# An expert stage's output projections, made two steps at a time instead of one

## The chip, the cores and the metric

The kernel runs on the eight cores of one Trainium2 chip. Each core has four images of 16 x 16 pixels with 64 channels, and works alone: nothing passes between the cores. The metric is the device time of the slowest core, in microseconds (us). A core has five engines with queues of their own: PE (TensorE, matmuls), DVE (VectorE), ACT (ScalarE), POOL (GpSimd) and SP (SyncE, which issues the DMAs). Each works through its own list in order and waits on semaphores for the others.

## The reference

What is computed, cut to what matters here:

```
x = x + conv_part(layernorm(x))              # covariance pooling, Newton iteration, two 3x3 convs, a gate
t = x as tokens                              # 1024 tokens of 64 channels on each core
n = layernorm(t)
d = top-2 softmax weights of n @ gate_w + gate_b       # 16 experts, two weights per token
hidden_e = silu(n @ w1_e) * (n @ w2_e)       # each expert: 64 -> 128
t = t + sum over e of d_e * (hidden_e @ w3_e)          # 128 -> 64
```

All 16 experts are computed for every token, and the weights d are zero for all but two.

## The kernel before

The two image pairs of a core are the two halves q = 0, 1 of the work, 512 tokens each. A step n = 0 to 15 does two experts for one half: n = 8q + k does experts 2k and 2k + 1 for half q. The first 33 us or so hold the loading of the weights, the convolution part and the gate of the first half; the gate of the second half is done beside steps 0 to 5 (the "late" stages).

What a step consists of, with its lines:

- `expand(n)` on PE: for each of the two experts e = 0, 1 four matmuls (L768, L769), high and low part of w1 into bank e, high and low part of w2 into bank 2 + e. There is one bank for each, so the expansion of step n for e waits until the product of step n - 1 for the same e has been made.
- the silu on ACT (L414), from bank e into `s_buf`.
- `hidden(n, e)` on DVE, here called the product (L585): `s_buf` times the bank of w2, into `g_buf`.
- `project(n)` on PE (L781): two products of 512 tokens through w3, each into one half of the partitions of bank 4 or 5 (n even or odd). The profile shows four matmuls for it. It waits for both products of step n, and for the weighing of step n - 2, which empties the bank.
- `weigh(n)` on DVE (L598): the projection times the tokens' weights `disp`, into one of four buffers `t_buf`.
- `accumulate(n)` on POOL (L332, L335): adds `t_buf` to the running sum `acc`. It is done for all steps but the last two.

The weights `disp` go through memory. A transpose on PE in step 1 (second half: step 7) and a copy on ACT are followed by a write to memory, and by reads that spread each expert's row over 64 partitions, in three parts: the first for weigh(0), the second for weigh(1) and weigh(2), the third for the rest of the half.

The order on each engine is written out by hand. PE does expand(n) and then project(n - 1). DVE does both products of step n, the late stages of that step, and then one weighing: weigh(n - 2) up to step 8, and weigh(n - 1) from step 8 on, so step 8 has two. Late stages on PE are the transposes of the tokens (L723, step 3) and the logits (L733, step 4). The sums of the first half are transposed (L790) in step 12.

The end on PE is: expand(15), project(14), half of the first L801 (which bring the running sum of steps 8 to 13 into other banks, and so wait for accumulate(13)), project(15), the other half, and then the L801 that add the weighed steps 14 and 15. DVE adds the result to x (L613), and a DMA writes it out.

Of the kernel before, what the change touches and what calls it, by code (L numbers as in the profile page):

```python
# [23 lines left out]
P = 128  # L24
PAIRS = B // 2
J = 2 * HW // P
TOK = J * P
M = HW
HALF = P // 2
EP = E // 2  # L30
# [6 lines left out]
DISPATCH_PARTS = ((slice(0, 1), slice(1, 3), slice(3, EP)),) * PAIRS  # L37
LAST_BANKS = (6, 0, 1, 2)
T_BUFS = 4
EPS_C, EPS_T = 1e-6, 1e-5  # L40


# [20 lines left out]

WARM_AFTER = {("POOLED", 1): 6, ("CONV1", 1): 1, ("TOKENS", 0): 2}
AT_DISPATCH = (1, 7)
AT_UNTRANSPOSE, AT_FINISH = 4, 6


# [6 lines left out]
def build(nc, x, conv_w1, conv_b1, conv_w2, conv_b2, gate_w, gate_b, ffn_w1, ffn_w2, ffn_w3, out):  # L75
# [6 lines left out]
    with ExitStack() as ctx:  # L82
        def sb(name, shape, dt=F32):
            return ctx.enter_context(nc.sbuf_tensor(name, shape, dt))

        def sem(name):
            return ctx.enter_context(nc.semaphore(name))
# [13 lines left out]
        w3 = sb("w3", [HID, E, C])  # L101
# [59 lines left out]
        disp = sb("disp", [P, PAIRS, EP, TOK])  # L161

        s_buf = sb("s_buf", [P, 2, TOK])
        g_buf = sb("g_buf", [P, 2, 2, TOK])
        t_buf = sb("t_buf", [P, T_BUFS, TOK])
        acc = sb("acc", [P, PAIRS, TOK])
        o_buf = sb("o_buf", [P, PAIRS, J * C])
# [2 lines left out]
        ps_h1, ps_h2, ps_y, ps_r = bank[0:2], bank[2:4], bank[4:6], bank[7]  # L170
# [39 lines left out]
        h1_made, h2_made, silu_done, hidden_made = sem("h1_made"), sem("h2_made"), sem("silu_done"), sem("hidden_made")  # L210
        y_made, weighed, accumulated, acc_T = sem("y_made"), sem("weighed"), sem("accumulated"), sem("acc_T")
# [75 lines left out]
        def _(pool):  # L287
# [40 lines left out]
            def accumulate(n):  # L328
                q, k = divmod(n, EP)
                pool.wait_ge(weighed, n + 1)  # L330
                if k == 1:
                    nc.gpsimd.tensor_tensor(acc[:, q, :], t_buf[:, (n - 1) % T_BUFS, :], t_buf[:, n % T_BUFS, :], ALU.add).then_inc(accumulated, 1)  # L332
                elif k > 1:
                    pool.wait_ge(accumulated, q * (EP - 1) + k - 1)
                    nc.gpsimd.tensor_tensor(acc[:, q, :], acc[:, q, :], t_buf[:, n % T_BUFS, :], ALU.add).then_inc(accumulated, 1)  # L335

# [9 lines left out]
        def _(act):  # L346
# [56 lines left out]
            def keep_dispatch(q):  # L403
                act.wait_ge(dispatch_T, q + 1)
                nc.scalar.activation(dT[:, q, :], dispatch_psum, ACT.Copy).then_inc(dT_kept, 1)

            def silu(n):
                for e in range(2):
# [5 lines left out]
                    nc.scalar.activation(s_buf[:, e, :], ps_h1[e][:, :], ACT.Silu).then_inc(silu_done, 1)  # L414
                    if e == 0 and n in AT_DISPATCH:
                        keep_dispatch(AT_DISPATCH.index(n))

# [11 lines left out]
        def _(dve):  # L429
# [148 lines left out]
            def hidden(n, e):  # L578
                done = 2 * n + e
                dve.wait_ge(silu_done, done + 1)  # L580
                dve.wait_ge(h2_made, done + 1)

                if e == 0 and n >= 2:
                    dve.wait_ge(y_made, n - 1)
                nc.vector.tensor_tensor(g_buf[:, n % 2, e, :], s_buf[:, e, :], ps_h2[e][:, :], ALU.mult).then_inc(hidden_made, 1)  # L585

            def weigh(n):
                q, k = divmod(n, EP)
                for own, arrived in zip(DISPATCH_PARTS[q], disp_in[q]):
                    if k == own.start:  # L590
                        for e in range(2):
                            dve.wait_ge(arrived[e], 16)
                dve.wait_ge(y_made, n + 1)

                if n >= T_BUFS:
                    before, kb = divmod(n - T_BUFS, EP)
                    dve.wait_ge(accumulated, before * (EP - 1) + max(1, kb))
                nc.vector.tensor_tensor(t_buf[:, n % T_BUFS, :], ps_y[n % 2][:, :], disp[:, q, k, :], ALU.mult).then_inc(weighed, 1)  # L598

            def finish(q, part):  # L600
                accT = ps_r[:, :].rearrange("p (j e c) -> p j e c", j=J, c=C)
                if part == 0:
                    dve.wait_ge(acc_T, q + 1)
                    nc.vector.tensor_tensor(by_token(o_buf, q), accT[:, :, 0, :], by_token(xs, q), ALU.add).then_inc(o_half, 1)
                else:
                    dve.wait_ge(o_half, q + 1)
                    nc.vector.tensor_tensor(by_token(o_buf, q), accT[:, :, 1, :], by_token(o_buf, q), ALU.add).then_inc(o_made, 1)
# [12 lines left out]
            for n in range(STEPS):  # L620
                for e in range(2):
                    hidden(n, e)
                for stage, c in late:
                    if LATE[stage] == n:
                        stage_of(stage, c)

                if 2 <= n <= EP:
                    weigh(n - 2)
                if n >= EP:
                    weigh(n - 1)  # L630
                if AT_FINISH <= n - EP < AT_FINISH + 2:
                    finish(0, n - EP - AT_FINISH)
            weigh(STEPS - 1)
# [3 lines left out]
        def _(pe):  # L637
# [107 lines left out]
            def transpose_dispatch(q):  # L745
                pe.wait_ge(dispatch_made, q + 1)
                if q:

                    pe.wait_ge(xst_left, PAIRS)
                else:  # L750

                    pe.wait_ge(conv1_kept, PAIRS)
                nc.tensor.transpose(dispatch_psum, dtok[:, q, :, :].rearrange("p e j -> p (e j)"), ident[:]).then_inc(dispatch_T, 1)

            def expand(n):
                q, k = divmod(n, EP)
                for e in range(2):
                    i = 2 * k + e

                    if q == 0 and i % W_EXPERTS == 0:  # L760
                        pe.wait_ge(w_split, 2 * (i // W_EXPERTS + 1))
                    if n:
                        pe.wait_ge(hidden_made, 2 * n + e - 1)
                    elif e:

                        pe.wait_ge(logits_kept, 1)
                    for to, high, low, made in ((ps_h1, w1h, w1l, h1_made), (ps_h2, w2h, w2l, h2_made)):
                        nc.tensor.matmul(to[e][:, :], high[:, i, :], xst[:, q, :], start=True, stop=False)  # L768
                        nc.tensor.matmul(to[e][:, :], low[:, i, :], xst[:, q, :], start=False, stop=True).then_inc(made, 1)  # L769
                    if e == 0 and n in AT_DISPATCH:  # L770
                        transpose_dispatch(AT_DISPATCH.index(n))

            def project(n):
                pe.wait_ge(hidden_made, 2 * n + 2)
                if n >= 2:
                    pe.wait_ge(weighed, n - 1)
                elif n == 0:

                    pe.wait_ge(tanh_made, PAIRS)
                for e, part in enumerate(halves):  # L780
                    last = nc.tensor.matmul(ps_y[n % 2][part, :], w3[:, 2 * (n % EP) + e, :], g_buf[:, n % 2, e, :], start=True, stop=True)  # L781
                last.then_inc(y_made, 1)

            def untranspose(q):

                pe.wait_ge(accumulated, (q + 1) * (EP - 1))

                pe.wait_ge(logits_kept, PAIRS)
                for j in range(J):
                    last = nc.tensor.transpose(ps_r[:, j * P:(j + 1) * P], acc[:, q, j * P:(j + 1) * P], ident[:])  # L790
                last.then_inc(acc_T, 1)
# [18 lines left out]
            for n in range(STEPS):  # L810
                if n == 0:
                    pe.wait_ge(xst_left, 1)
                    pe.wait_ge(xst_right, 1)
                expand(n)
                if n == 1:
                    pe.wait_ge(w3_in, 16)
                if n:
                    project(n - 1)
                for stage, c in late:
                    if LATE[stage] == n:  # L820
                        stage_of(stage, c)
                if n - EP == AT_UNTRANSPOSE:
                    untranspose(0)

            pe.wait_ge(dT_kept, PAIRS)
            pe.wait_ge(hidden_made, 2 * STEPS - 1)
            untranspose_last(0, range(J // 2))
            project(STEPS - 1)
            untranspose_last(0, range(J // 2, J))
            for part in range(1, 1 + LAST_STEPS):  # L830
# [26 lines left out]
```

## Time and profile before

| | |
|---|---|
| median of 3 runs | 93.91 us (93.84 to 94.26) |
| profiled execution, first to last instruction of the slowest core (core 0) | 92.2 us |
| spans of the other cores | 89.5 to 92.1 us |
| PE busy | 76.5 us (83%) |
| DVE busy | 58.8 us (64%) |
| ACT busy | 33.0 us (36%) |
| POOL busy | 35.0 us (38%) |
| L781, 64 matmuls on PE | 17.3 us |
| L768 and L769, 128 matmuls on PE | 54.7 us |
| L585, 32 products on DVE | 21.7 us |
| L598, 16 weighings on DVE | 10.9 us |

The times are those of the slowest of eight cores. The profiled execution is given as a span; the timed runs have 1.7 us more than this span (93.91 - 92.2), for what lies before the first and after the last instruction. Busy PE counts overlapping matmuls once, and a matmul's end includes the time in which the next one already runs; the distance from start to start tells more than the length. The chain of work that ended last is to 60% on PE.

### The profile page before, as it was taken

Reading aid. Unit: us, or ns where it says so; the run is one execution under the profiler, and the core shown is the slowest. Engines: PE = TensorE matmul, PEld = TensorE weight load, DVE = VectorE, ACT = ScalarE, POOL = GpSimd, SP = SyncE. Lnnn points to the kernel's source line nnn. Section 1 sums busy time; section 2 is a strip of 40 time slices with the busy share of each in tenths; the row PEclk is TensorE's granted clock in tenths of the full one; section 3 lists DMA queues with packets and bytes.
Section 4 is the critical chain, followed back from the end, with each engine's and each line's share of the span. In section 5 each row is a group of like instructions: output and inputs, shape, how many; then the busy total and the mean of one; then the engine's idle time right before and its main releaser. Section 6 shows DMA issues by size and latency. Waiting matters only on the chain.

```text
span 92.2 us, 1364 instructions; the slowest of 8 cores (89.5 to 92.2 us)
## 1 busy us (share of the span) xinstructions
PE 76.5 (83%) x395; PEld 46.7 (51%) x395; DVE 58.8 (64%) x194; ACT 33.0 (36%) x84; POOL 35.0 (38%) x60
## 2 busy tenths in 40 slices
PE   0059456490999999999995999999999999999990
PEld 0016144370985687744561744654475447445480
DVE  5777244159356757887736699558756865677650
ACT  6031153981311505435542235622552253335000
POOL 5145070999905003050003257732911355145000
PEclk9999999999999999999999999999999999999999
DMA  2599991182000000003399920005599920000011
GB/s 48 155 218 212 214 182 29 19 190 40 7 0 0 4 0 0 0 14 114 48 270 209 220 56 7 0 14 81 106 279 199 213 39 0 0 0 0 0 57 57
DMA packets 10135, 7.60 MB, mean 83 GB/s; under 512 B 3344, under 2 KB 8080, under 8 KB 10128
## 3 DMA queue, kind: packets, MB, share of 16 engines
q1 hardware_dynamic: 10128, 7.52, 38.7%
q8 instruction: 3, 0.05, 0.2%
q14 instruction: 4, 0.03, 0.1%
HBM read 7.19 MB, written 0.33 MB: 82 GB/s over the span
## 4 chain that ended last, share of the span: by engine, by line
PE 60%; DMA 19%; SPq 7%; DVE 5%; ACT 3%; issue 2%; ACTq 0%; DVEq 0%
PE bank L768 16%; PE bank L781 14%; PE bank L769 14%; DMA w_raw<-in_L_ffn_w 10%; DMA disp<-dispatch 7%; PE bank L640 5%; PE bank L743 5%; SPq L260 4%; PE bank L801 3%; DMA dispatch<-dT 2%; SPq L279 2%; ACT w1h L401 2%; PE bank L733 1%; DVE gw_parts L447 1%; DVE gw_parts L445 1%
## 5 line engine op out<-in xcount | busy, mean ns | idle before, releaser
L414 ACT ACTIVATE s_buf<-bank 128x512 f32<-128x512 f32 x32 | 19.1, 598 | 27.3 <-PE bank L769 27.3
L585 DVE TENSOR_TENSOR g_buf<-s_buf,bank 128x512 f32<-128x512 f32 x32 | 21.7, 685 | 9.3 <-ACT s_buf L414 8.5
L781 PE MATMUL bank<-g_buf,w 128*64 128x512 f32 x64 | 17.3, 617 | 0.9 <-DVE t_buf L598 0.9
L335 POOL TENSOR_TENSOR acc<-acc,t_buf 128x512 f32<-128x512 f32 x10 | 12.9, 1286 | 13.3 <-DVE t_buf L598 12.9
L768 PE MATMUL bank<-xst,w1h 128*128 128x512 f32 x32 | 15.1, 470 | 0.0
L598 DVE TENSOR_TENSOR t_buf<-bank,disp 128x512 f32<-128x512 f32 x16 | 10.9, 688 | 4.2 <-PE bank L781 1.9
L768 PE MATMUL bank<-xst,w2h 128*128 128x512 f32 x32 | 13.3, 417 | 0.0
L769 PE MATMUL bank<-xst,w1l 128*128 128x512 f32 x32 | 13.3, 416 | 0.0
L769 PE MATMUL bank<-xst,w2l 128*128 128x512 f32 x32 | 13.0, 407 | 0.0
L768 PEld LDWEIGHTS bank<-xst,w1h 128*128 128x128 f32 x32 | 6.4, 200 | 10.0 <-DVE g_buf L585 7.3
L332 POOL TENSOR_TENSOR acc<-t_buf 128x512 f32<-128x512 f32 x2 | 2.6, 1280 | 13.5 <-DVE t_buf L598 13.5
L768 PEld LDWEIGHTS bank<-xst,w2h 128*128 128x128 f32 x32 | 6.4, 201 | 1.6
L769 PEld LDWEIGHTS bank<-xst,w2l 128*128 128x128 f32 x32 | 6.4, 201 | 1.6
L769 PEld LDWEIGHTS bank<-xst,w1l 128*128 128x128 f32 x32 | 6.5, 202 | 0.8
L781 PEld LDWEIGHTS bank<-g_buf,w 128*64 128x64 f32 x64 | 3.2, 134 | 6.5 <-issue 6.1
L649 PE MATMUL bank<-ident,xn 128*128 128x128 f32 x4 | 1.7, 463 | 5.6 <-DVE xn L469 5.5
L326 POOL TENSOR_TENSOR w1l<-w_raw,w1h 128x512 fp32r<-128x512 f32 x4 | 5.1, 1267 | 3.4 <-ACT w1h L401 3.4
L326 POOL TENSOR_TENSOR w2l<-w_raw,w2h 128x512 fp32r<-128x512 f32 x4 | 5.1, 1268 | 2.5 <-ACT w2h L401 2.5
L311 POOL TENSOR_TENSOR rstd<-spread,minus_half 128x2 f32<-128x2 f32 x4 | 2.8, 720 | 5.7 <-DVE spread L460 5.7
L743 PE MATMUL bank<-w1h 128*128 128x512 f32 x9 | 4.9, 679 | 0.0
L512 DVE SCALAR_TENSOR_TENSOR cT<-bank,eye 128x64 f32<-128x64 f32 x6 | 1.3, 225 | 4.7 <-PE bank L640 4.6
L303 POOL TENSOR_TENSOR rstd<-spread,minus_half 128x2 f32<-128x2 f32 x4 | 2.8, 708 | 3.6 <-DVE spread L460 3.6
(118 smaller groups left out, 95.6 us busy)
## 6 DMA issues: line engine op xcount, KB each, us to landing
disp<-dispatch SPq DMA_DIRECT2D x4, 640.0 KB, 10.0
w_raw<-in_L_ffn_w SPq DMA_DIRECT2D x4, 512.0 KB, 9.1
disp<-dispatch SPq DMA_DIRECT2D x4, 256.0 KB, 6.2
w<-in_L_ffn_w SPq DMA_DIRECT2D x1, 512.0 KB, 5.5
disp<-dispatch SPq DMA_DIRECT2D x4, 128.0 KB, 3.6
xs<-in_x SPq DMA_DIRECT2D x2, 128.0 KB, 2.3
out<-o_buf SPq DMA_DIRECT2D x2, 128.0 KB, 1.8
cw<-in_L_conv_w SPq DMA_DIRECT2D x4, 16.0 KB, 4.1
```

The source lines that it names most:

```text
L260: sp.dma_start(raw[part, :, :], w.rearrange("e c h -> c e h")).then_inc(arrived[h], 16)
L303: nc.gpsimd.tensor_tensor(rstd[:, c, own], spread[:, c, own], minus_half[:, own], ALU.pow).then_inc(rstd_made, 1)
L326: nc.gpsimd.tensor_tensor(low[:, part, :], raw[:, part, :], high[:, part, :].bitcast(F32), ALU.subtract).then_inc(w_split, 1)
L335: nc.gpsimd.tensor_tensor(acc[:, q, :], acc[:, q, :], t_buf[:, n % T_BUFS, :], ALU.add).then_inc(accumulated, 1)
L414: nc.scalar.activation(s_buf[:, e, :], ps_h1[e][:, :], ACT.Silu).then_inc(silu_done, 1)
L585: nc.vector.tensor_tensor(g_buf[:, n % 2, e, :], s_buf[:, e, :], ps_h2[e][:, :], ALU.mult).then_inc(hidden_made, 1)
L598: nc.vector.tensor_tensor(t_buf[:, n % T_BUFS, :], ps_y[n % 2][:, :], disp[:, q, k, :], ALU.mult).then_inc(weighed, 1)
L640: last = nc.tensor.matmul(to[image, :], left[image, :], right[image, :], start=start, stop=stop)
L743: nc.tensor.matmul(bank[3][:, 0:W_EXPERTS * HID], w1h[:, 0, :], w1h[:, parts[0], :].rearrange("p e h -> p (e h)"), start=True, stop=True)
L768: nc.tensor.matmul(to[e][:, :], high[:, i, :], xst[:, q, :], start=True, stop=False)
L769: nc.tensor.matmul(to[e][:, :], low[:, i, :], xst[:, q, :], start=False, stop=True).then_inc(made, 1)
L781: last = nc.tensor.matmul(ps_y[n % 2][part, :], w3[:, 2 * (n % EP) + e, :], g_buf[:, n % 2, e, :], start=True, stop=True)
```

## The change

`g_buf` has four buffers instead of two. PE does project(n - 2) and project(n - 1) together behind expand(n) in every odd step n from 3 on, project(0) still behind expand(1), and project(15) still at the end. DVE takes the weighings from a table: for each step it gives the weighings that stand behind that step's products and late stages. POOL, ACT and SP keep their lists.

```
+G_BUFS = 4
...
+WEIGHED_AT = {2: (0,), 4: (1, 2), 6: (3, 4), 8: (5, 6), 9: (7, 8), 11: (9, 10), 13: (11, 12), 15: (13, 14)}
...
-        g_buf = sb("g_buf", [P, 2, 2, TOK])
+        g_buf = sb("g_buf", [P, G_BUFS, 2, TOK])
...
-                if e == 0 and n >= 2:
-                    dve.wait_ge(y_made, n - 1)
-                nc.vector.tensor_tensor(g_buf[:, n % 2, e, :], s_buf[:, e, :], ps_h2[e][:, :], ALU.mult).then_inc(hidden_made, 1)
+                if e == 0 and n >= G_BUFS:
+                    dve.wait_ge(y_made, n - G_BUFS + 1)
+                nc.vector.tensor_tensor(g_buf[:, n % G_BUFS, e, :], s_buf[:, e, :], ps_h2[e][:, :], ALU.mult).then_inc(hidden_made, 1)
...
-                if 2 <= n <= EP:
-                    weigh(n - 2)
-                if n >= EP:
-                    weigh(n - 1)
+                for m in WEIGHED_AT.get(n, ()):
+                    weigh(m)
...
-                    last = nc.tensor.matmul(ps_y[n % 2][part, :], w3[:, 2 * (n % EP) + e, :], g_buf[:, n % 2, e, :], start=True, stop=True)
+                    last = nc.tensor.matmul(ps_y[n % 2][part, :], w3[:, 2 * (n % EP) + e, :], g_buf[:, n % G_BUFS, e, :], start=True, stop=True)
...
-                if n:
+                if n == 1:
+                    project(0)
+                elif n % 2:
+                    project(n - 2)
                     project(n - 1)
```

PE around the logits (L733) of step 4, with what stands ahead of them, in the program before: the last rows of step 4's expansion (L768, L769), project(3), the logits, and the beginning of step 5's expansion.

```order
L768 MATMUL bank<-xst,w2h 128x512
L769 MATMUL bank<-xst,w2l 128x512
L781 MATMUL bank<-g_buf,w 64x512 x2
L733 MATMUL bank<-gw_parts,xst 128x32 x4
L768 MATMUL bank<-xst,w1h 128x512
```

The same place in the changed program, to the end of step 5 (L768 and L769 keep their lines there, and so does L781).

```order
L733 MATMUL bank<-gw_parts,xst 128x32 x4
L768 MATMUL bank<-xst,w1h 128x512
L769 MATMUL bank<-xst,w1l 128x512
L768 MATMUL bank<-xst,w2h 128x512
L769 MATMUL bank<-xst,w2l 128x512
L768 MATMUL bank<-xst,w1h 128x512
L769 MATMUL bank<-xst,w1l 128x512
L768 MATMUL bank<-xst,w2h 128x512
L769 MATMUL bank<-xst,w2l 128x512
L781 MATMUL bank<-g_buf,w 64x512 x4
```

Project(3) has moved from ahead of the logits to behind step 5's expansion, where project(4) follows it.

DVE from step 13 to the end, in the program before: each pair of products (L585) has one weighing (L598) behind it, with the two additions of the first half's result (L604, L607) after those of steps 14 and 15.

```order
L585 TENSOR_TENSOR g_buf<-s_buf,bank 128x512 x2
L598 TENSOR_TENSOR t_buf<-bank,disp 128x512
L585 TENSOR_TENSOR g_buf<-s_buf,bank 128x512 x2
L598 TENSOR_TENSOR t_buf<-bank,disp 128x512
L604 TENSOR_TENSOR o_buf<-bank,xs 128x256
L585 TENSOR_TENSOR g_buf<-s_buf,bank 128x512 x2
L598 TENSOR_TENSOR t_buf<-bank,disp 128x512
L607 TENSOR_TENSOR o_buf<-bank,o_buf 128x256
L598 TENSOR_TENSOR t_buf<-bank,disp 128x512
```

The same stretch in the changed program, where the products have L587, the weighings L600, and the additions L606 and L609.

```order
L587 TENSOR_TENSOR g_buf<-s_buf,bank 128x512 x2
L600 TENSOR_TENSOR t_buf<-bank,disp 128x512 x2
L587 TENSOR_TENSOR g_buf<-s_buf,bank 128x512 x2
L606 TENSOR_TENSOR o_buf<-bank,xs 128x256
L587 TENSOR_TENSOR g_buf<-s_buf,bank 128x512 x2
L600 TENSOR_TENSOR t_buf<-bank,disp 128x512 x2
L609 TENSOR_TENSOR o_buf<-bank,o_buf 128x256
L600 TENSOR_TENSOR t_buf<-bank,disp 128x512
```

Weigh(13) has moved from step 14 to step 15, where it stands with weigh(14) behind the last two products.

PE from the last expansion to the end, before: project(14), two of the first four L801, project(15), the other L801.

```order
L769 MATMUL bank<-xst,w2l 128x512
L781 MATMUL bank<-g_buf,w 64x512 x2
L801 MATMUL bank<-eye,acc 128x64 x2
L781 MATMUL bank<-g_buf,w 64x512 x2
L801 MATMUL bank<-eye,acc 128x64 x2
L801 MATMUL bank<-eye,t_buf 128x64 x8
```

And in the changed program:

```order
L769 MATMUL bank<-xst,w2l 128x512
L781 MATMUL bank<-g_buf,w 64x512 x4
L801 MATMUL bank<-eye,acc 128x64 x2
L781 MATMUL bank<-g_buf,w 64x512 x2
L801 MATMUL bank<-eye,acc 128x64 x2
L801 MATMUL bank<-eye,t_buf 128x64 x8
```

Project(13), which stood behind step 14's expansion, has come behind step 15's, ahead of project(14); what follows is in the same order.

## Rows read from the trace of the kernel before

**Rows 1.** Spans and mean granted TensorE clock of the two latest cores.

```profile
core 0: 92.2 us, clock 1.000
...
core 7: 92.1 us, clock 1.000
```

**Rows 2.** Timeline, PE of core 0, one step: start us, length us, engine, line, [idle before].

```profile
71.99 1.08 PE L781 MATMUL bank<-g_buf,w 128*64 128x512 f32 x4
73.00 0.50 PE L768 MATMUL bank<-xst,w1h 128*128 128x512 f32 x1
73.34 0.40 PE L769 MATMUL bank<-xst,w1l 128*128 128x512 f32 x1
...
74.04 0.40 PE L768 MATMUL bank<-xst,w1h 128*128 128x512 f32 x1
...
75.06 1.08 PE L781 MATMUL bank<-g_buf,w 128*64 128x512 f32 x4
```

**Rows 3.** Timeline, PE of core 0, the two halves of one projection.

```profile
62.79 0.65 PE L781 MATMUL bank<-g_buf,w 128*64 128x512 f32 x2
63.27 0.60 PE L781 MATMUL bank<-g_buf,w 128*64 128x512 f32 x2
63.80 0.50 PE L768 MATMUL bank<-xst,w1h 128*128 128x512 f32 x1
```

**Rows 4.** Timeline, DVE of core 0, in the step of rows 2.

```profile
73.12 0.69 DVE L598 TENSOR_TENSOR t_buf<-bank,disp 128x512 f32<-128x512 f32 x1 [0.17 <-PE bank L781]
...
74.40 0.69 DVE L585 TENSOR_TENSOR g_buf<-s_buf,bank 128x512 f32<-128x512 f32 x1 [0.59 <-ACT s_buf L414]
...
75.33 0.69 DVE L585 TENSOR_TENSOR g_buf<-s_buf,bank 128x512 f32<-128x512 f32 x1 [0.24 <-ACT s_buf L414]
```

**Rows 5.** Timeline of core 2, where step 1's expansion waits for a product.

```profile
35.24 0.68 DVE L585 TENSOR_TENSOR g_buf<-s_buf,bank 128x512 f32<-128x512 f32 x1
...
35.98 0.50 PE L768 MATMUL bank<-xst,w1h 128*128 128x512 f32 x1
```

**Rows 6.** Timeline of core 0, DVE and PE, at the second part of the dispatch.

```profile
49.13 0.69 DVE L598 TENSOR_TENSOR t_buf<-bank,disp 128x512 f32<-128x512 f32 x1 [1.56 <-DMA disp<-dispatch]
49.73 1.28 DVE L585 TENSOR_TENSOR g_buf<-s_buf,bank 128x512 f32<-128x512 f32 x2
...
49.97 1.08 PE L781 MATMUL bank<-g_buf,w 128*64 128x512 f32 x4 [0.93 <-DVE t_buf L598]
```

**Rows 7.** Timeline of core 7, PE and DVE, steps 3 to 6.

```profile
46.45 1.08 PE L781 MATMUL bank<-g_buf,w 128*64 128x512 f32 x4 [0.89 <-DVE t_buf L598]
...
49.86 1.08 PE L781 MATMUL bank<-g_buf,w 128*64 128x512 f32 x4
...
51.33 0.48 PE L768 MATMUL bank<-xst,w1h 128*128 128x512 f32 x1
...
54.39 0.50 PE L768 MATMUL bank<-xst,w1h 128*128 128x512 f32 x1
...
50.13 0.69 DVE L585 TENSOR_TENSOR g_buf<-s_buf,bank 128x512 f32<-128x512 f32 x1 [0.24 <-ACT s_buf L414]
51.59 0.23 DVE L555 TENSOR_TENSOR lg_high<-bank,gb 128x64 f32<-128x64 f32 x1 [0.77 <-PE bank L733]
...
52.43 0.67 DVE L598 TENSOR_TENSOR t_buf<-bank,disp 128x512 f32<-128x512 f32 x1
```

**Rows 8.** Timeline of core 0, from step 14 to the first L801.

```profile
79.53 0.50 PE L768 MATMUL bank<-xst,w1h 128*128 128x512 f32 x1
...
82.71 0.69 DVE L598 TENSOR_TENSOR t_buf<-bank,disp 128x512 f32<-128x512 f32 x1 [0.17 <-PE bank L781]
...
83.48 1.29 POOL L335 TENSOR_TENSOR acc<-acc,t_buf 128x512 f32<-128x512 f32 x1 [1.77 <-DVE t_buf L598]
...
85.66 0.66 PE L801 MATMUL bank<-eye,acc 128*128 128x64 f32 x4
```

**Rows 9.** Busy time of the engines in the stretch behind rows 6, core 0.

```profile
49.97:60.00 10.03, 10.03 (x43) 5.54 (x45) 8.12 (x29) 4.05 (x8) 5.98 (x7) 1.00 0.39 80
```

## The prediction, made before the changed kernel ran

> **What bounds the kernel now.** I read four views in this order. First the spans of the cores: core 0 (92.2 us, the profiled page) and core 7 (92.1) end last, both at a granted clock of 1.000 [rows 1]. The time is that of the slowest core, so both are followed. Then one expert step in the timeline of PE [rows 2]: from one projection (L781) to the next 3.07 us pass, without an idle note. The four L781 take 1.01 (71.99 to 73.00), the first matmul of the next expansion holds PE for 0.34 instead of the 0.233 that the later ones keep (73.34 to 74.04 is three of them), and from 73.34 to 75.06 lie seven such spacings (1.63) and 0.09 more ahead of the projection. So a step is 1.87 for eight expansion matmuls, 1.01 for the projection, and about 0.20 for going into L781 and out of it. From step 5 on PE sets the pace. Then DVE beside it [rows 4]: the first product (L585) starts 1.40 after the expansion's first L768 (73.00 to 74.40) and takes 0.69. That product releases the next step's expansion, so it is due 2.09 after the start, and in the kernel before it is asked for only 3.07 after it: 1 us of slack. Last the dispatch: core 0 waits 0.93 on PE for weigh(1), which waited for its DMA [rows 6]; core 7 waits 0.89 for weigh(0) [rows 7].
>
> **The change, part by part.** The projections of two steps now follow each other, so every odd step has both and every even step from 2 on has none.
>
> *Transitions.* One going in and out of L781 per pair goes, 0.20. Inside one projection the second pair of L781 starts 0.48 after the first and the next instruction 0.53 after that [rows 3]. Two projections in a row are thus taken as 3 x 0.48 + 0.53 = 1.97; the bound above is 2 x 1.01 = 2.02, the one below four times 0.48, 1.92.
>
> *What is late next.* With no projection between them, PE reaches the second expansion of a pair 0.34 + 7 x 0.233 = 1.97 after the first began. Its first matmul needs bank 0 free, so the first product of the step before must have ended: 1.40 + 0.69 = 2.09 [rows 4]. How long PE takes to wake is seen on core 2, where PE did wait for L585: 35.24 + 0.68 = 35.92, and L768 at 35.98, so 0.06 [rows 5]. The second expansion starts at 2.15, not 1.97, and after a wait its first matmul is again a slow one (0.34): it ends at 2.15 + 1.97 = 4.12. The second half is not late: the other product starts 0.93 after the first (74.40 to 75.33), ends at 3.02, and PE asks for it at 2.15 + 0.34 + 0.70 = 3.19. A pair is then 4.12 + 0.09 + 1.97 = 6.18 against 2 x 3.07 = 6.14: **+0.04, taken as +0.05**, with bounds -0.01 (1.92) and +0.09 (2.02). The transition saved is spent on the wait and the restart. Pairs 6/7, 8/9 and 10/11 are of this kind: +0.15. In pair 12/13 the transposes of the first half's sums (L790) now stand between the two expansions and cover the wait: 1.97 + 0.09 + 0.41 + 1.97 + 0.09 + 1.97 = 6.50, where 0.41 is the time they held PE before, worked out as the excess of the old pair, 79.53 - 73.00 = 6.53 [rows 2, 8], over 6.14, which is 0.39, rounded up for a way in. That is -0.03.
>
> *Start of the steps (2 to 5).* Project(2) still waits for weigh(0), behind the same expansions; project(1) only moves between them. So core 7's wait ends at 46.45 as before. Now expansion 5 goes ahead of project(3), and this fills a wait for weigh(1), but DVE now does weigh(1) behind both products of step 4 and the logits' three kinds of instruction. On core 7: expansion 4 ends at 49.86 - 0.09 = 49.77, the logits hold PE 51.33 - 49.86 - 1.01 = 0.46, expansion 5 takes 1.97, PE asks for project(3) at 52.29. DVE: last product of step 4 at 50.13, the next instruction 0.60 later (instructions of this size follow each other so: 49.13 to 49.73 [rows 6]), logits and maxima 52.43 - 51.59 = 0.84, so weigh(1) runs from 51.57 to 52.26; PE wakes 0.15 later (core 0: 49.13 + 0.69 = 49.82, L781 at 49.97 [rows 6]): 52.41. Then 1.97: expansion 6 at 54.38, where it was (54.39 [rows 7]). **Nothing on core 7.** Core 0 is spared its wait of 0.93 for the second part of the dispatch, which lands at 49.1 [rows 6], while DVE now comes to weigh(1) only near 50.7 (core 7's 51.57 less the 0.89 that core 0 does not wait at weigh(0)); with the rest as on core 7 this is **-0.9** there.
>
> *g_buf with four buffers.* The wait of a product for the projection four steps back is always long met; no instruction is added. Cost nothing: if it were late, the products would be, and they have no other cover. No DMA is added or moved on SP's queue. The second dispatch's transpose stands at the same place of step 7, about 1 us earlier since project(5) is now behind it; its landing was no wait before, and isn't now.
>
> *The end.* Here the change costs most. Weigh(13), then POOL's accumulate(13), then the first L801 on PE hang together. Before, project(13) stood behind expansion 14, so the sum was ready while expansion 15 ran: weigh(13) at 82.71, POOL at 83.48 for 1.29, that is until 84.77, and L801 at 85.66 found it done 0.89 earlier [rows 8]. Now project(13) stands behind expansion 15. Counted from expansion 14's start: projection at 4.12 + 0.09 = 4.21; weigh 1.13 after a projection's start (71.99 to 73.12 [rows 2, 4]) at 5.34; 0.69 to 6.03; POOL 0.08 later (82.71 + 0.69 = 83.40 to 83.48) at 6.11; 1.29 to 7.40; PE awake at 7.46 (bound above 7.55, with 0.15). Before it was 85.66 - 79.53 = 6.13. **+1.33.** PE itself is free at 6.18, so it idles 1.28. Queued behind that L801 are project(15), whose products are ready by then, and through it weigh(15), the rest of L801 and the output, all on the path to the end; none of it runs meanwhile, as the program has the L801 first. Bounds: +1.2 (1.92 for the projections leaves POOL's chain as it is; only the wait before expansion 15 could be smaller by 0.1) to +1.42.
>
> *Sum.* Core 7: 0 + 0.15 - 0.03 + 1.33 = +1.45, span 92.1 + 1.45 = 93.55. Core 0: -0.9 + 1.45 = +0.55, 92.75. The slowest core is then core 7, 1.35 over the 92.2 of the kernel before. The median of the runs, 93.91, lies 1.7 over the profiled span; with that kept, 93.91 + 1.35 gives **95.3 us**.
>
> **The rivals.** (a) *No core waits at weigh(0).* Core 7's wait there is a matter of when its dispatch lands; where only the wait for weigh(1) occurs, it is filled. For it: on core 0 weigh(0) delayed nothing. Against: core 7 is one of the two latest. 93.91 + 0.55 = 94.5. (b) *Not slower: the second expansion is not held.* Place: the first L768 of every odd step. If the first product were done by 1.91 instead of 2.09, a pair would cost 0.34 + 15 x 0.233 + 0.09 + 1.97 = 5.90, 0.24 less than before; with three such pairs (-0.72), the end at +1.33 less the 0.28 by which expansion 15 would be done sooner, and core 0's -0.9: 93.91 - 0.7 + 1.05 - 0.9 = 93.4. For it: the wait is only 0.18 long by my sum, so it hangs on little. Against: the 1.40 is the same in each row of this kind, and core 7 must lose its wait too. (c) *The clock falls in the wait of 1.28 us at the end.* The projection behind it alone holds PE 1.01 [rows 2]; at the lower of the two levels (1.2 against 2.4 GHz) it takes twice that: 95.3 + 1.0 = 96.3 at least. Against it: on core 0 the granted clock was 1.00 in the stretch right behind the wait of 0.93 [rows 9]. The Trainium skill ("TensorE: Matmul & The Clock Gate", section "HAM oscillation — how this bites in real kernels") says that waits between bursts of matmuls can put the array back to half clock, so that the next burst starts cold. By that rule the time is 96.3 or more; by the row, which shows a wait nearly as long without a loss, it is 95.3, and I take the row. (d) *The change does not do what it says*, because PE waits somewhere else so that pairs don't follow each other: project(n) of a pair needs weigh(n - 2), and at step 5 that comes 0.12 late by the sum above (52.41 against 52.29). Against it: from step 6 on no late stage of DVE stands ahead of the weighings. If each of the other pairs waited 0.12 as well, four of them: 95.8.
>
> **How the numbers follow.** Forecast 0.66 (95.3; its own range 95.0 to 95.6). (a) 0.17. (b) 0.07. (c) 0.03. (d) 0.07. Leaving out (b) and (c), 0.10, and the far edge of (a), the range is 94.3 to 95.9. A change under 0.5% (93.44 to 94.38) can't be told from none here. Slower: the forecast, (c), (d) and most of (a), 0.86; same: the rest of (a) and half of (b), 0.08; faster: the other half of (b), and what I have not seen, 0.06.
>
> **What would show it.** In the changed trace: groups of eight L781 every 6.2 us; PE idle or a weight load released by the product ahead of every odd step's first L768, near 0.2 us, and none at step 13; no wait of 0.93 on core 0 near 49 us, but one on core 7 near 46; POOL's last sum starting after expansion 15, and PE idle some 1.3 us ahead of the first L801, with DVE and POOL in the chain that ended last. The forecast is wrong if that last wait is under 0.8, or if pairs are under 6.0 or over 6.4.

## The result, and the profile after

The changed kernel takes 94.65 us (median of 14 runs, 93.86 to 95.53) against 93.91 (14 runs, 93.11 to 94.64). The ratio is 1.0082, with a 95% interval of 1.0044 to 1.012: it is slower, by 0.4 to 1.1 us. The forecast was 95.3, slower; the time lies in the range, 0.65 under the likeliest value. Medians here and below are of all runs, while ratios leave out the slow ones (some executions of any of these kernels take a per cent or more longer), so the two need not agree to the last digit.

The spans of two cores of the changed kernel, the earliest and the latest, answer to [rows 1]:

```profile
core 0: 90.7 us, clock 1.000
...
core 5: 92.8 us, clock 1.000
```

The chain of work that ended last, by engine and by line, as the page has it:

```profile
PE 56%; DVE 11%; DMA 11%; issue 7%; SPq 5%; ACT 4%; POOL 3%; POOLq 1%; DVEq 0%; ACTq 0%
PE bank L768 15%; PE bank L769 13%; PE bank L781 12%; DMA w_raw<-in_L_ffn_w 11%; PE bank L640 5%; PE bank L743 5%; SPq L262 4%; POOL acc L337 3%; PE bank L801 3%; DVE g_buf L587 2%; ACT w1h L403 2%; DVE t_buf L600 1%; POOLq L84 1%; DVE gw_parts L449 1%; PE bank L723 1%
```

PE has gone from 60% to 56% of the chain. The transfer of the dispatch, 7% before, is no longer among its pieces, and POOL's sums and DVE's products have come into it.

One pair of steps on PE, core 5: start, length, engine, line. It answers to [rows 2, 3].

```profile
64.61 0.65 PE L781 MATMUL bank<-g_buf,w 128*64 128x512 f32 x2
...
65.09 0.60 PE L781 MATMUL bank<-g_buf,w 128*64 128x512 f32 x2
...
65.52 0.60 PE L781 MATMUL bank<-g_buf,w 128*64 128x512 f32 x2
...
65.95 0.60 PE L781 MATMUL bank<-g_buf,w 128*64 128x512 f32 x2
...
66.48 0.50 PE L768 MATMUL bank<-xst,w1h 128*128 128x512 f32 x1
66.82 0.40 PE L769 MATMUL bank<-xst,w1l 128*128 128x512 f32 x1
...
68.63 0.50 PE L768 MATMUL bank<-xst,w1h 128*128 128x512 f32 x1
...
70.69 0.65 PE L781 MATMUL bank<-g_buf,w 128*64 128x512 f32 x2
```

The pair takes 70.69 - 64.61 = 6.08. The second expansion is held until a product has emptied its bank, and starts 2.15 after the first (66.48 to 68.63), as in the forecast to the hundredth. This is called the hold below. The two projections take 1.87 (0.48, 0.43, 0.43, 0.53), not the forecast 1.97: only the first group of a row of L781 has the 0.48.

The end on core 5, DVE, POOL and PE, with idle time and its releaser in brackets; it answers to [rows 8].

```profile
78.79 0.50 PE L768 MATMUL bank<-xst,w1h 128*128 128x512 f32 x1
...
83.00 1.94 PE L781 MATMUL bank<-g_buf,w 128*64 128x512 f32 x8
...
84.13 0.69 DVE L600 TENSOR_TENSOR t_buf<-bank,disp 128x512 f32<-128x512 f32 x1 [0.17 <-PE bank L781]
84.90 1.26 POOL L337 TENSOR_TENSOR acc<-acc,t_buf 128x512 f32<-128x512 f32 x1 [3.18 <-DVE t_buf L600]
...
86.31 0.63 PE L801 MATMUL bank<-eye,acc 128*128 128x64 f32 x4 [1.37 <-POOL acc L337]
```

From expansion 14 to the first L801 it is 7.52 (78.79 to 86.31), before 6.13. The wait of 1.37 for POOL's last sum stands there on all eight cores.

One wait more was not foreseen, ahead of expansion 7, again on core 5:

```profile
53.37 1.16 DVE L567 TENSOR_TENSOR gap<-tops 128x4 f32<-128x4 f32 x1
...
56.38 0.50 PE L768 MATMUL bank<-xst,w1h 128*128 128x512 f32 x1 [0.59 <-DVE g_buf L587]
```

The gate's subtraction (`gap`, a token's best logit less its second best, 128 x 4 numbers) takes 1.16 us, on every core, where the kernel before took 0.23. The products of step 6, which stand behind it, come late, and PE waits 0.57 to 0.59 on every core.

**Where the time went.** The cleanest measure is the stretch from the start of project(0) to the first L801 on cores that do not wait for the dispatch. Its ends are, on core 1 of the kernel before:

```profile
37.67 1.08 PE L781 MATMUL bank<-g_buf,w 128*64 128x512 f32 x4
...
82.90 0.66 PE L801 MATMUL bank<-eye,acc 128*128 128x64 f32 x4
```

and on core 0 of the changed one:

```profile
37.71 1.08 PE L781 MATMUL bank<-g_buf,w 128*64 128x512 f32 x4
...
84.23 0.63 PE L801 MATMUL bank<-eye,acc 128*128 128x64 f32 x4 [1.37 <-POOL acc L337]
```

That is 45.23 before (45.22 or 45.23 on the four cores without such a wait) and 46.52 after. By the starts of the expansions within it:

| part of the stretch | before | after | change | forecast |
|---|---|---|---|---|
| project(0) to expansion 6 | 14.06 | 13.87 | -0.19 | 0 |
| steps 6 and 7 | 6.25 | 6.74 | +0.49 | +0.05 |
| steps 8 and 9 | 6.13 | 6.08 | -0.05 | +0.05 |
| steps 10 and 11 | 6.13 | 6.08 | -0.05 | +0.05 |
| steps 12 and 13, with L790 | 6.53 | 6.23 | -0.30 | -0.03 |
| expansion 14 to the first L801 | 6.13 | 7.52 | +1.39 | +1.33 |
| sum | 45.23 | 46.52 | +1.29 | +1.45 |

### The profile page after: what moved, and what is told of

Its sections match the earlier page's. It is cut to its first block, busy times and chain, and to the rows that moved or that the text cites. A ratio compares the mean times of both kernels' runs of the same rounds, so it can differ in the third digit from the quotient of the medians.

```text
span 92.8 us, 1364 instructions; the slowest of 8 cores (90.7 to 92.8 us)
## 1 busy us (share of the span) xinstructions
PE 75.9 (82%) x395; PEld 47.2 (51%) x395; DVE 59.3 (64%) x194; ACT 32.9 (35%) x84; POOL 35.0 (38%) x60
## 3 DMA queue, kind: packets, MB, share of 16 engines
q1 hardware_dynamic: 10128, 7.52, 38.3%
## 4 chain that ended last, share of the span: by engine, by line
PE 56%; DVE 11%; DMA 11%; issue 7%; SPq 5%; ACT 4%; POOL 3%; POOLq 1%; DVEq 0%; ACTq 0%
PE bank L768 15%; PE bank L769 13%; PE bank L781 12%; DMA w_raw<-in_L_ffn_w 11%; PE bank L640 5%; PE bank L743 5%; SPq L262 4%; POOL acc L337 3%; PE bank L801 3%; DVE g_buf L587 2%; ACT w1h L403 2%; DVE t_buf L600 1%; POOLq L84 1%; DVE gw_parts L449 1%; PE bank L723 1%
## 5 line engine op out<-in xcount | busy, mean ns | idle before, releaser
L587 DVE TENSOR_TENSOR g_buf<-s_buf,bank 128x512 f32<-128x512 f32 x32 | 21.6, 685 | 10.0 <-ACT s_buf L416 9.2
L781 PE MATMUL bank<-g_buf,w 128*64 128x512 f32 x64 | 15.9, 607 | 0.1
L768 PE MATMUL bank<-xst,w1h 128*128 128x512 f32 x32 | 15.0, 469 | 0.6 <-DVE g_buf L587 0.6
L600 DVE TENSOR_TENSOR t_buf<-bank,disp 128x512 f32<-128x512 f32 x16 | 10.7, 687 | 4.3 <-PE bank L781 3.3
L769 PE MATMUL bank<-xst,w1l 128*128 128x512 f32 x32 | 13.4, 418 | 0.0
L768 PE MATMUL bank<-xst,w2h 128*128 128x512 f32 x32 | 13.3, 416 | 0.0
L769 PE MATMUL bank<-xst,w2l 128*128 128x512 f32 x32 | 13.2, 413 | 0.0
L768 PEld LDWEIGHTS bank<-xst,w1h 128*128 128x128 f32 x32 | 6.4, 200 | 9.3 <-DVE g_buf L587 4.3
L781 PEld LDWEIGHTS bank<-g_buf,w 128*64 128x64 f32 x64 | 3.8, 135 | 7.4 <-issue 6.9
L769 PEld LDWEIGHTS bank<-xst,w2l 128*128 128x128 f32 x32 | 6.4, 201 | 1.6
L768 PEld LDWEIGHTS bank<-xst,w2h 128*128 128x128 f32 x32 | 6.4, 201 | 1.5
L769 PEld LDWEIGHTS bank<-xst,w1l 128*128 128x128 f32 x32 | 6.5, 202 | 0.6
```

What stands on the lines that cost most here:

```text
L587: nc.vector.tensor_tensor(g_buf[:, n % G_BUFS, e, :], s_buf[:, e, :], ps_h2[e][:, :], ALU.mult).then_inc(hidden_made, 1)
```

## The experiments

Times are compared with runs of the kernel before on the same chip, whose median was 93.71, 93.59 and 93.89 in the three groups. "The stretch" is the one of the table, on cores without a wait for the dispatch.

### The last two projections apart again

```
                 if n == 1:
                     project(0)
+                elif n >= STEPS - LAST_STEPS:
+                    project(n - 1)
                 elif n % 2:
...
-WEIGHED_AT = {..., 13: (11, 12), 15: (13, 14)}
+WEIGHED_AT = {..., 13: (11, 12), 14: (13,), 15: (14,)}
```

> The changed kernel, but the last two projections of the loop apart again: project(13) with its weighing in step 14, project(14) in step 15. Theory A (the loss is the end: weigh(13) and POOL's last sum now come after the last expansion, PE idle 1.37 us): that wait goes, 94.65 - 1.35 = 93.3, which is 0.6 below the kernel before. Theory B (the loss is the hold of the second expansion of each pair): one of five holds goes, about 94.4.

93.34 us, ratio 0.9983 (0.9942 to 1.0025): no different from the kernel before. The stretch is 45.14. POOL's last sum and the first L801 on core 3:

```profile
83.38 1.29 POOL L337 TENSOR_TENSOR acc<-acc,t_buf 128x512 f32<-128x512 f32 x1 [1.05 <-DVE t_buf L600]
...
85.55 0.66 PE L801 MATMUL bank<-eye,acc 128*128 128x64 f32 x4
```

The sum is made 0.88 ahead of its use (84.67 against 85.55), and the wait is gone. Theory A holds: the end is worth 1.38 of the stretch, and of the time 1.3 by the medians, 0.9 by the two ratios.

### The pair at the end alone, in the kernel before

```
-                if n:
+                if n == STEPS - 1:
+                    project(n - 2)
+                if n and n != STEPS - 2:
                     project(n - 1)
...
-                if n >= EP:
+                if EP <= n < STEPS - 2:
                     weigh(n - 1)
+                if n == STEPS - 1:
+                    weigh(n - 2)
+                    weigh(n - 1)
```

(and four buffers of `g_buf`.)

> The kernel before with one thing of the change: project(13) and project(14) together behind expansion 15, weigh(13) and weigh(14) behind the products of step 15 (and four buffers of g_buf). Theory A: the whole end comes along, +1.3 to +1.4, so 95.2 to 95.3, more than the full change costs, since nothing is given back elsewhere. Theory B: a fifth of the loss, 94.1.

95.7 us, ratio 1.0178 (1.0107 to 1.0249). The wait is the same as in the full change, here on core 5:

```profile
86.13 1.26 POOL L335 TENSOR_TENSOR acc<-acc,t_buf 128x512 f32<-128x512 f32 x1 [3.91 <-DVE t_buf L598]
...
87.54 0.63 PE L804 MATMUL bank<-eye,acc 128*128 128x64 f32 x4 [1.37 <-POOL acc L335]
```

On core 6, which does not wait for the dispatch, the stretch is 46.60, 1.37 over the kernel before. From both sides, then: taken out the pair at the end gives back about 1, put in alone it costs 1.7 (1.0 to 2.3), in the median more than the full change.

### An expansion's wait, parted

```
-                        pe.wait_ge(hidden_made, 2 * n + e - 1)
+                        pe.wait_ge(silu_done, 2 * n + e - 1)
...
                     for to, high, low, made in ((ps_h1, w1h, w1l, h1_made), (ps_h2, w2h, w2l, h2_made)):
+                        if n and made is h2_made:
+                            pe.wait_ge(hidden_made, 2 * n + e - 1)
```

> The changed kernel, where an expansion's wait is parted: its two matmuls into the bank of w1 wait only for the silu that empties that bank, those into the bank of w2 for the product. If the hold at the first matmul of each odd step (0.17 and a slow first matmul, 0.28 in all) comes from that wait alone, pairs go from 6.08 to about 5.82, step 7's wait of 0.57 shrinks by about 0.4 and expansion 15 ends 0.28 sooner: 94.65 - 0.25 x 2 - 0.4 - 0.28 = 93.5. If the time between the expansions is something else (a fixed cost of the weights' loads), pairs stay at 6.08 and the time at 94.6.

93.44 us, ratio 0.9952 (0.9909 to 0.9994). One pair on PE, core 0:

```profile
63.47 1.94 PE L783 MATMUL bank<-g_buf,w 128*64 128x512 f32 x8
65.34 0.50 PE L770 MATMUL bank<-xst,w1h 128*128 128x512 f32 x1
...
67.31 0.39 PE L770 MATMUL bank<-xst,w1h 128*128 128x512 f32 x1
...
69.27 1.94 PE L783 MATMUL bank<-g_buf,w 128*64 128x512 f32 x8
```

The second expansion starts 1.97 after the first, the pair takes 5.80, and the first matmul of that expansion is an ordinary one (0.39 long, not 0.50). The pair of steps 6 and 7 goes from 6.74 to 6.28. The wait for POOL at the end stays at 1.37, as nothing touched it. So the hold comes from that wait alone, and it is what the pairs would have gained: 0.28 each.

### The same edit on the kernel before

> The kernel before with the expansion's wait parted, as in the earlier run on the changed kernel, and nothing else. In the kernel before no expansion waits for a product from step 2 on (1 us of slack), so by my reading nothing is gained: 93.7, within 0.2 of the kernel before, and the steps stay at 3.07. If the parted wait itself makes expansions faster, without a pair, steps fall under 3.0 and the time by 1 us.

94.03 us, ratio 1.0049 (1.0004 to 1.0094): no gain. The steps stay at 3.06 to 3.07, and the stretch at 45.23 on core 1, which has no wait. The parted wait is worth something only where two expansions follow each other.

### The gate's subtraction moved on DVE

```
                 elif stage == "TOP":
...
                     last.then_inc(top_made, 1)
+                    dve.wait_ge(top_made, c + 1)
+                    nc.vector.tensor_tensor(gap[:, c, :], ...).then_inc(gap_made, 1)
                 elif stage == "PLACES":
...
-                    nc.vector.tensor_tensor(gap[:, c, :], ...).then_inc(gap_made, 1)
```

> The changed kernel with the small subtraction of the gate (gap, 128x4) moved on DVE from behind the products of step 5 to behind the maxima of step 4, where POOL does not add. Theory C (the subtraction, 1.16 us in the changed kernel and 0.23 before, waits for POOL's addition of the same moment, and delays the products that expansion 7 needs): it takes at most 0.25, the wait of 0.57 ahead of step 7's expansion falls to about 0.2, weigh(1) comes 0.25 later, and the time is 0.2 to 0.4 lower, about 94.35. Rival (the 1.16 has to do with the stage itself): it stays long, and the time goes up by its 0.9 at step 5.

94.57 us, ratio 1.0077 (1.0036 to 1.0119), where 94.35 was expected. On core 7:

```profile
51.14 0.17 DVE L566 TENSOR_TENSOR gap<-tops 128x4 f32<-128x4 f32 x1
...
52.08 1.94 PE L782 MATMUL bank<-g_buf,w 128*64 128x512 f32 x8 [0.40 <-DVE t_buf L601]
...
56.36 0.50 PE L769 MATMUL bank<-xst,w1h 128*128 128x512 f32 x1 [0.28 <-DVE g_buf L588]
```

The subtraction is short again, 0.17, and the wait ahead of expansion 7 halves, but weigh(1) comes later and PE waits 0.40 for it instead of up to 0.16. Most of what is won at step 7 is lost at step 5: the stretch is 46.45, where it was 46.52. It speaks for theory C but moved DVE's list too, so POOL was tried by itself.

### POOL kept from adding at that moment

```
-        "FIRST": 5, "WEIGHTS": 3}
+        "FIRST": 5, "WEIGHTS": 2}
```

> The changed kernel with one edit on POOL's list alone: the gate's weights of the second half stand ahead of the third addition (of step 2) instead of behind it, so POOL waits for DVE's gate and adds nothing while DVE makes the subtraction (gap). DVE's list is the same. Theory C (the subtraction waits for POOL's addition of that moment): gap falls from 1.16 to about 0.2, the products of step 6 come 0.9 earlier, the wait ahead of step 7's expansion falls from 0.57 to the 0.17 of the other pairs, and the time by 0.4, to 94.25. Rival (the subtraction is slow because of its own place on DVE): 1.16 stays, and the time at 94.6.

94.59 us, ratio 1.0105 (1.0024 to 1.0186). DVE's list is untouched, and on core 7 the rows are:

```profile
53.50 0.16 DVE L567 TENSOR_TENSOR gap<-tops 128x4 f32<-128x4 f32 x1
...
55.77 1.28 POOL L337 TENSOR_TENSOR acc<-acc,t_buf 128x512 f32<-128x512 f32 x1
...
56.23 0.50 PE L768 MATMUL bank<-xst,w1h 128*128 128x512 f32 x1 [0.28 <-DVE g_buf L587]
```

With POOL's addition out of the way the subtraction takes 0.16, not 1.16: theory C holds. The stretch falls from 46.52 to 46.22, 0.3 where 0.4 was expected; that is within what the time's interval can't tell, so a gain in time is not shown. Only half of the delay is gone: the wait ahead of expansion 7 falls from 0.57 to 0.28, and expansion 7 starts 2.42 after expansion 6, where the other pairs have 2.15 and this one had 2.70. On this core the silu of step 6 ends at 55.18 and its first product starts at 55.48, 0.30 later, where 0.03 is usual for a product that DVE waits for. The same 0.30 stands on all eight cores, and on all eight in the run with the subtraction moved on DVE; why is open.

### Both kernels without a wait for the dispatch

```
-                        for e in range(2):
-                            dve.wait_ge(arrived[e], 16)
...
+                for h in range(2):
+                    dve.wait_ge(w1_in[h], 16)
...
-                nc.vector.tensor_tensor(t_buf[...], ps_y[n % 2][:, :], disp[:, q, k, :], ALU.mult)
+                nc.vector.tensor_tensor(t_buf[...], ps_y[n % 2][:, :], w1_raw[:, parts[k % W_PARTS], :]..., ALU.mult)
```

> The kernel before, where the weighing takes a loaded piece of w1 in place of the dispatch's weights and so waits for no dispatch (the transfers run as before; the tokens' true weights are left out of the result). Theory A: on cores with a wait of 0.6 to 0.9 us on PE for the dispatch that wait is gone, and from project(0) to the first L801 every core takes 45.2 us, as those without a wait do now; the time falls by 0.5 to 0.8, to about 93.2. If these waits do not decide the slowest core, it stays at 93.8.

> The same in the changed kernel (the tokens' true weights left out again). Theory A: the changed kernel hardly waits for the dispatch, so from project(0) to the first L801 it stays at 46.5 and the time at 94.4 to 94.6; against the other kernel without this wait it is then 1.3 slower, not the 0.75 of the full comparison, the difference being what the change gives back. If the change gives nothing back there, the distance stays 0.75.

Both leave the tokens' true weights out of the result. The kernel before: 93.28 us, ratio 0.997 (0.994 to 1.0), and a stretch of 45.22 or 45.23 on all eight cores. The changed one: 94.63, ratio 1.0109 (1.0075 to 1.0143), stretch 46.6 on all eight. The distance between the two is 1.35, as expected. But the waits for the dispatch are worth only 0.3 (0 to 0.6) to the kernel before, not the 0.5 to 0.8 that I expected, nor the 0.9 of core 0 in the profiled execution. (The stretch is 46.6 and not 46.5, and L801 waits 1.54 here: weigh(13) starts 1.29 after its projection's start on core 0 instead of 1.13. This edit puts two semaphore waits ahead of every weighing; that they cost the 0.16 is likely and not shown.)

### The fill at step 5 alone, in the kernel before

The pair of project(3) and project(4) behind expansion 5, weigh(1) and weigh(2) behind step 4's products and gate, the rest as before.

> The kernel before with only the pair at step 5: project(3) and project(4) behind expansion 5, weigh(1) and weigh(2) behind the products and the gate of step 4. It shows what the change gives back at the dispatch. From project(2) to project(5) a core without a wait goes from 9.99 to about 9.87, and a core that waited for weigh(1) loses up to 0.9 of waiting; a wait for weigh(0) stays. So 93.3 to 93.6, 0.1 to 0.4 below the kernel before. If filling gives nothing: 93.8.

94.13 us, ratio 1.004 (0.9991 to 1.009): the expectation missed, and no gain is shown. Core 5 shows what took its place:

```profile
51.71 1.16 DVE L565 TENSOR_TENSOR gap<-tops 128x4 f32<-128x4 f32 x1
...
53.98 0.69 DVE L598 TENSOR_TENSOR t_buf<-bank,disp 128x512 f32<-128x512 f32 x1
...
54.82 1.08 PE L783 MATMUL bank<-g_buf,w 128*64 128x512 f32 x4 [0.67 <-DVE t_buf L598]
```

With the weighings moved, the subtraction meets POOL's addition here too, and weigh(3), which stands behind the gate in this order, is late: PE waits 0.66 or more ahead of project(5) on all eight cores. The run tells nothing about the dispatch by itself; the pair above does.

### The parts together

Three kernels start from the changed one, with the last two projections apart and the expansion's wait parted: one with nothing more, one with the subtraction moved on DVE, one with POOL's list changed.

> The same without the early subtraction: the last two projections apart and the expansion's wait parted. By the sums 94.65 - 1.35 - 0.5 - 0.4 = 92.4. It tells whether the early subtraction is worth anything once the wait is parted: my guess is that it costs as much at project(3) (weigh(1) 0.25 later) as it gives in step 7, so both kernels within 0.2.

> The changed kernel with three edits at once: the last two projections apart, the expansion's wait parted, the gate's subtraction early. Each acts at another place, so they add: 1.35 at the end, 0.25 in each of two pairs and 0.4 in step 7 from the parted wait, and 0 to 0.2 from the subtraction: about 92.4, 1.4 below the kernel before. If a shared resource (DVE) limits the steps once PE does not wait, less than 1.5 of the 2.2 comes: about 93.2.

> The last two projections apart, the expansion's wait parted, and POOL's weights ahead of its third addition: the best of the parts together. Against the kernel with the first two, 6.28 in the pair of steps 6 and 7 should fall by 0.3 to 0.4, as no subtraction waits for POOL: 91.5, 2.2% below the kernel before. If DVE is busy there anyway, 91.9.

| kernel | time, us | ratio (95% interval) | stretch, us |
|---|---|---|---|
| apart and parted | 91.87 | 0.9812 (0.9779 to 0.9845) | 43.85 |
| and subtraction early on DVE | 91.97 | 0.982 (0.9789 to 0.9852) | 43.78 |
| and POOL later | 92.3 | 0.9853 (0.9773 to 0.9933) | 43.54 |

All three beat both kernels, the one before by 1.5 to 1.9%. Among themselves the times can't be told apart; by the stretch, POOL later is the best, 1.7 under the kernel before, and its pair of steps 6 and 7 takes 5.98 where the first has 6.28. The first two came in about 0.5 under the 92.4 expected of them, the third 0.8 over its 91.5.

## Why the prediction was right or wrong

**The end: right.** Weigh(13), POOL, L801, forecast +1.33, measured +1.39 in the stretch, and shown from both sides by taking it out and by putting it in alone. The links up to POOL came as forecast: weighing 1.13 after the projection's start (83.00 to 84.13), POOL 0.08 after the weighing's end, for 1.26 instead of 1.29. PE was awake 0.15 after POOL's end (86.16 to 86.31), which the prediction had as its bound; the 0.06 that it counted was too little.

**The hold of the second expansion: right as a mechanism, its pair mis-sized.** 2.15 was forecast and measured; the parted wait shows the cause. The pair itself came out at -0.05, not +0.05. The wrong term is the 1.97 for two projections, which measured 1.87: I charged three groups 0.48 each, and only the first of a row has it. That is 0.10 a pair, and takes the pair below its lower bound of -0.01, since the 1.92 behind that bound was still too high. The -0.19 of the start is of the size of this term in its two pairs.

**Pair 12/13: wrong in size,** -0.30 for -0.03. Of the 0.27 missed, 0.10 is the same term; most of the rest is L790, counted with 0.09 for the way in and 0.41 of its own. Behind an expansion, as core 5 shows, it costs 0.35 and the way in nothing (0.23 is the usual distance):

```profile
74.30 0.39 PE L769 MATMUL bank<-xst,w2l 128*128 128x512 f32 x1
74.53 0.60 PE L790 MATMUL bank<-ident,acc 128*128 128x128 f32 x4
74.88 0.48 PE L768 MATMUL bank<-xst,w1h 128*128 128x512 f32 x1
```

**Steps 6 and 7: missed.** I had DVE's late stage behind the products of step 5 at its old length. The pair brought two weighings at once, so POOL added the second of them just while DVE made the subtraction. The rows of the kernel before carry the sign of it, and I passed over them. Core 0:

```profile
53.29 1.28 POOL L335 TENSOR_TENSOR acc<-acc,t_buf 128x512 f32<-128x512 f32 x1 [2.06 <-DVE t_buf L598]
...
54.37 0.23 DVE L565 TENSOR_TENSOR gap<-tops 128x4 f32<-128x4 f32 x1
```

The subtraction ends at 54.60, 0.03 after POOL's addition (54.57), and is longer than the 0.16 that it takes where POOL does not add. In the changed kernel, on core 5, it starts 0.14 after POOL's addition has begun and ends 0.01 after it has ended (53.23 + 1.29 = 54.52, and 53.37 + 1.16 = 54.53):

```profile
53.23 1.29 POOL L337 TENSOR_TENSOR acc<-acc,t_buf 128x512 f32<-128x512 f32 x1
```

The Trainium skill states this ("SBUF — State Buffer", section "SBUF: two separate sides"): POOL and DVE share a pair of ports, whichever instruction comes first holds it to its end, and a DVE instruction with two inputs in SBUF (the memory that holds the tiles) needs it against a POOL instruction that reads SBUF. The subtraction has two such inputs; the products and weighings, with one input in PSUM (the banks that PE writes), run beside POOL at their 0.69. The runs agree with the rule: 1.16 beside POOL, 0.16 without.

This is more than half of the +0.49, not all of it: with POOL's list changed the pair goes from 6.74 to 6.45 on core 0, so 0.29 comes back. The rest goes with the product that starts 0.30 behind its silu, and its cause is open. By the prediction's own sign (a pair over 6.4) this pair, at 6.74, is one that it had wrong.

**The dispatch: the step that, as far as the runs show, made the sum too high.** The forecast rested on core 7 waiting 0.89 for weigh(0) in the changed kernel as in the one before, so that nothing of the fill would show in the slowest core. In the profiled execution of the changed kernel core 7 waits under 0.1 and core 5, the slowest, 0.2 (their stretches are 46.60 and 46.73). The wait comes and goes: about 0.5 on one or two cores in three of the experiments that start from the changed kernel. A wait of one execution was taken for a term of every run. In the profiled execution of the kernel before without any such wait, the spans of the cores still go from 89.4 to 91.6, as project(0) starts between 37.68 and 39.88: which core ends last is settled there mostly ahead of the steps, and this fits a wait of 0.9 on one core being worth only 0.3. The other half of that step was right: PE's waits for weigh(1) are gone, but for the 0.16 behind DVE, and the kernel before had only about 0.3 of such waits to lose. 1.29 of the stretch less 0.3 is 1.0, inside the measured 0.4 to 1.1; the forecast of 1.35 is not. By the medians, 1.35 between the two kernels without these waits less 0.74 between those with them, it would be 0.6 that is given back; which of the two is nearer stays open.

**The rivals.** (a), no core held at weigh(0), was priced at 94.5 and comes closest, though not with its reason alone: waits for weigh(0) are rare, not absent. (b), no hold, is refuted by the 2.15 in pairs 8/9 and 10/11; made true by the parted wait, and with the end still in, it gives 93.44 where 93.4 was priced, in part by luck, as that price has 0.9 for the dispatch where 0.3 was found. (c), the clock, is refuted; the windows behind the wait, core 5, show a granted clock of 1.00 (the third number from the right) in the wait and in the 3.7 us of work behind it:

```profile
84.90:86.30 1.40, 0.04 (x2) 0.02 (x1) 1.02 (x2) 0.00 (x0) 1.26 (x1) 1.00 0.00 0
86.30:90.00 3.70, 3.69 (x27) 2.82 (x28) 1.00 (x3) 0.00 (x0) 0.00 (x0) 1.00 0.10 35
```

The rule of the Trainium skill named there is neither shown nor contradicted in general: a wait of 1.37 did not bring it on here, and the waits in that page's own case are longer. (d), pairs that wait elsewhere: the wait at step 5 is there, 0.14 to 0.16 where 0.12 was worked out. Of the later pairs one alone came late, 6/7, at nearly four times the price of 0.12 and for a reason I had not seen. So the time lies in the range partly because two misses, +0.44 at steps 6 and 7 and -0.66 in the other pairs and the start, largely cancelled.

## What to carry to other kernels

Batching like work on one engine moves its results later for everything behind it: follow the last batch through to the end of the program first, since there nothing is left to hide it. Taking work from between two dependent stages removes their cover too; where a stage waits for one semaphore on behalf of two buffers, part the wait, so that each matmul waits for the buffer it writes. And a wait seen on some cores of one execution is a distribution, not a term: look whether the cores without it show the same sum.

## What the runs showed of the hardware that was not expected

- A DVE subtraction of 128 x 4 numbers, both inputs in SBUF, took 1.16 us while POOL added 128 x 512 and 0.16 when it did not; it ended 0.01 after POOL's addition.
- Projections in a row: the groups of L781 start 0.48, 0.43 and 0.43 after each other, so a second projection costs 0.86 where a lone one has 1.01.
- The first matmul of an expansion behind a projection is 0.34 from the next, not 0.233 (66.48 to 66.82). One that PE had to wait for has the same 0.34 although it follows a matmul of its own kind: behind the hold on core 5 the second expansion takes 70.69 - 68.63 - 0.09 = 1.97. In the kernel with the parted wait it is gone (0.23).
- PE idle for 1.37 us near the end did not lower the granted clock: 1.00 in the wait and in the 3.7 us behind it.
